# Who empties the first relation layer's output, who subtracts the weights' upper parts, and in which order the bases are combined, in a four-part graph network kernel

## The chip, the cores and the metric

One core of a Trainium2 chip runs the whole program in one launch. The metric is the device time in microseconds (us). TensorE multiplies, VectorE, ScalarE and GpSimd do elementwise work, and SyncE (SP) issues most transfers.

## The reference

A node table `x` of 625 x 512 fp32 goes through four residual graph networks (L0 to L3), each on `relu(layernorm(x))`. The change touches the last two. L2 has three layers; before them `h = relu(feat @ W_init.T)`:

```python
fwd_neigh = _mean_agg(h, src, dst, n) @ W_fwd[l].T
bwd_neigh = _mean_agg(h, dst, src, n) @ W_bwd[l].T
h = relu(concatenate((h, fwd_neigh, bwd_neigh), axis=1) @ W_self[l].T)
```

L3 is a relation network, called twice (basis1, then basis2, a ReLU between), with 2 relations and 30 bases of 512 x 512:

```python
w = einsum('rb,bio->rio', att, basis)
x_j = x[col]
for r in range(2):
    gate = sigmoid(x_j @ gate_w[r, :, 0])
    msgs.append(gate[:, None] * x_j @ w[r])
msg = where((edge_type == 0)[:, None], msgs[0], msgs[1])
return segment_sum(msg, row, num_segments=x.shape[0]) + x @ root + bias
```

## The kernel before

The 625 nodes are padded to 640 = 5 chunks of 128 (`NC` = 5) and the 512 columns are 4 chunks of 128 (`K4` = 4). The ten thousand edges have become dense 640 x 640 count matrices (`adj`, `meanf`, `meanb`), so that every aggregation is a product by TensorE. Each engine has its own program, written out by hand; the engines meet only at semaphores.

**PSUM slots.** A `Plan` numbers TensorE's outputs in the order of its program. From `aggT` on they go round four slots of 1024 columns, so each output needs the one four places back to have been taken (`plan.open`). The plan says which engine takes each stage: `act` is ScalarE, `dve` is VectorE. `s_by_act` and `s_by_dve` count their takes.

**Products in three parts.** In L2's layers and L3's outputs an fp32 operand is split into `upper` (rounded to fp32r by ScalarE) and `rest` (the difference), and three products are added: upper x upper, upper x rest, rest x upper. ScalarE takes a transposed output twice (L934 in full, L935 rounded), and GpSimd subtracts (L731, 640 columns each, four to a stage). For the weights ScalarE rounds (L952, three of 2048 columns) and GpSimd subtracts (L739). `s_rest` counts all of GpSimd's subtractions.

**The three layers of L2.** TensorE: F (4 outputs, L1534), B (4 outputs, L1534), then L{l} (5 outputs of 36 products, L1843), whose first output waits for the rests of h, F and the weights, and midway for those of B; then transposes of the new h (L1524). GpSimd's order is: rests of h, of F, of the three weights, of B. ScalarE starts the loads of the next layer's weights (three of 1 MB) when L{l} is taken.

**The basis combination.** VectorE adds 30 bases into each of two relations' weights, once for each call of L3 (layer 0 and 1): `acc` holds 128 x 2 x 2048, the input rows of a weight being split into 4 groups of 512 columns. SP loads each basis in two halves (512 KB, 128 x 1024) round three buffers; for each half VectorE does one instruction for each relation (L1398), so 60 half-bases and 120 instructions a layer. The two halves of a basis alternate. Behind layer 0's 60, SP stores `acc` to `rel_d`; VectorE waits for that store, clears `acc` again (L1387) and starts layer 1. VectorE does 6 half-bases of layer 1, then the layer norm statistics (which follow L2's last outputs), then the other 54. Layer 0's weights are loaded back from `rel_d`; layer 1's stay in `acc`.

**L3.** For each call TensorE does: transposes of the nodes (T{l}, L1524), gates (L1534), P{l}0 and P{l}1 (4 outputs each, L1534), which need ScalarE's gated nodes `gx` (L973), then O{l}: five outputs of 4 root products (L1871, fp32) and 24 products with the split weights (L1880). ScalarE rounds the relation weights into `rel_upper` (L980), GpSimd subtracts (L750, two of 2048 columns). O0 is taken by VectorE, which adds the bias (L1424) and then does one ReLU over all (L1426); only then TensorE transposes (T1). O1 is added to `xs` by VectorE (L1430), and SP stores the result. VectorE's program has the takes of O0 behind all of the combination:

```python
stats(5, xs, add_h)
combine(1, 1, NBASE // 3 - 1)
for m in range(NC):
    dve.wait_ge(s_job, plan.number("O0", m))
    dve.tensor_tensor(hn[:, m, :], plan.slot(ps, "O0", m)[:, 0:D], rows[:, 0, :], ALU.add)
dve.tensor_scalar(hn[:, :, :], hn[:, :, :], 0.0, None, ALU.max).then_inc(s_h3, 1)
```

## Time and profile before

| what | value |
|---|---|
| median of three runs | 1557.14 us (1555.56 to 1559.97) |
| profiled execution, its own time | 1553.38 us |
| its span | 1551.2 us |
| granted TensorE clock, mean | 0.905 |
| TensorE busy | 1249.1 us |
| VectorE busy | 948.7 us |
| GpSimd busy | 589.7 us |
| ScalarE busy | 340.4 us |

The span is the profiled execution from its first to its last instruction; all start times below count from its begin. Busy times are sums for an engine over the span. The granted clock is 1.0 at 2.4 GHz and 0.5 at 1.2 GHz. A number in brackets with an arrow, `[2.41 <-POOL wA_r L731]`, is idle time just before an instruction and what ended it. PE is TensorE, DVE VectorE, ACT ScalarE, POOL GpSimd.

### The profile page before, as it was taken

The numbers are of one execution on the slowest core, as the hardware profiler recorded it, in microseconds if no ns is written. First come the engines' busy times: TensorE is split into PE (matmuls) and PEld (weight loads), VectorE is DVE, ScalarE is ACT, GpSimd is POOL, SyncE is SP. The second block draws the span as 40 slices with busy tenths as digits, with TensorE's granted clock in tenths as the row PEclk, the third lists the DMA queues.
The fourth block names the chain that finished last, engine by engine and source line by source line (L and its number), as shares of the span: only waits on it lengthen the run. The fifth ranks groups of instructions, "written<-read, shape, count | busy, mean of one in ns | idle before, by whom it ended". The sixth has DMA issues, their size and how long they took to land.

```text
span 1551.2 us, 16638 instructions
## 1 busy us (share of the span) xinstructions
PE 1249.1 (81%) x5630; PEld 831.4 (54%) x5649; DVE 948.7 (61%) x1382; ACT 340.4 (22%) x493; POOL 589.7 (38%) x430
## 2 busy tenths in 40 slices
PE   4699488689975999997587767899999969903895
PEld 4454245445542775446277764467675755602564
DVE  7551588736546343430699934898998759996000
ACT  2202112221113221015311133232304143000410
POOL 5777777447733000002177600272706316100310
PEclk8799789799997999996899998999999979956898
DMA  6327488668630112002011120537365564673000
GB/s 224 79 74 236 145 292 304 223 197 252 188 94 1 42 41 70 1 32 59 12 41 41 37 112 0 190 109 260 106 198 195 164 248 128 202 221 98 0 0 33
DMA packets 79099, 191.91 MB, mean 124 GB/s; under 512 B 13182, under 2 KB 16219, under 8 KB 75460
## 3 DMA queue, kind: packets, MB, share of 16 engines
q1 hardware_dynamic: 57188, 119.48, 23.5%
q0 software_dynamic: 18928, 52.64, 12.0%
q10 hardware_dynamic: 2928, 19.01, 3.1%
q8 instruction: 40, 0.66, 0.2%
q14 instruction: 15, 0.12, 0.0%
HBM read 168.98 MB, written 22.03 MB: 123 GB/s over the span
## 4 chain that ended last, share of the span: by engine, by line
PE 46%; DVE 16%; POOL 13%; issue 11%; ACT 6%; DMA 5%; DVEq 1%; SPq 1%; ACTq 0%; POOLq 0%
PE ps L1534 10%; PE ps L1843 7%; DVE aux L1398 6%; POOL etab_d L676 5%; PE ps L1714 5%; PE ps L1704 4%; POOL work_r L739 3%; PE ps L1503 3%; PE ps L1645 3%; PE ps L1880 2%; PE ps L1683 2%; POOL aux L708 2%; PE ps L1524 2%; PE ps L1871 1%; DMA xs<-in_x 1%
## 5 line engine op out<-in xcount | busy, mean ns | idle before, releaser
L1398 DVE SCALAR_TENSOR_TENSOR aux<-att,attb,aux 128x1024 f32<-128x1024 f32 x160 | 251.3, 1630 | 15.1 <-DMA att<-in_L_gnn_basis 14.1
L1534 PE MATMUL ps<-wA,hn 128*128 128x512 f32 (+1 forms) x480 | 132.4, 438 | 5.9 <-issue 5.9
L1398 DVE SCALAR_TENSOR_TENSOR aux<-wA,attb,aux 128x1024 f32<-128x1024 f32 x80 | 133.1, 1703 | 5.1 <-DMA wA<-in_L_gnn_basis 5.0
L725 POOL DMA_INDIRECT fT<-u_d,dstx x84 | 101.1, 1204 | 79.8 <-DVE work L1349 40.8
L1289 DVE TENSOR_SCALAR work<-iota,srcf,flag 128x640 bf16<-128x640 f16 x168 | 63.2, 442 | 89.9 <-PE ps L1684 89.8
L676 POOL DMA_INDIRECT etab_d<-aux,edge x80 | 96.7, 1208 | 45.5 <-issue 44.3
L1534 PEld LDWEIGHTS ps<-wA,hn 128*128 128x128 f32 x480 | 73.4, 193 | 64.7 <-issue 64.7
L1645 PE MATMUL ps<-work,hT 128*128 128x512 f32 x168 | 91.9, 636 | 6.9 <-DVE work L1243 5.6
L1534 PE MATMUL ps<-aux,wA 128*128 128x512 f32 (+1 forms) x320 | 91.0, 448 | 7.0 <-issue 3.5
L1777 PE MATMUL ps<-work_r 128*128 128x256 f32 x280 | 70.5, 292 | 21.5 <-DVE wA_r L1356 21.5
L1871 PE MATMUL ps<-work,hT 128*128 128x512 f32 x80 | 37.9, 618 | 59.6 <-DVE hn L1424 59.6
L731 POOL TENSOR_TENSOR aux_r<-aux,hT_r 128x640 fp32r<-128x640 f32 x12 | 22.0, 1862 | 160.4 <-ACT hT_r L935 160.4
L1534 PEld LDWEIGHTS ps<-aux,wA 128*128 128x128 f32 x320 | 50.0, 196 | 47.8 <-issue 44.2
L1714 PE MATMUL ps<-wA,aux 128*128 128x512 f32 x160 | 73.1, 599 | 1.2 <-issue 1.2
L717 POOL MEMSET wA<- 36x32 f32 x1 | 0.1, 118 | 188.9 <-PE ps L1714 188.9
L1777 PE MATMUL ps<-wA_r,work_r 128*128 128x256 f32 x280 | 69.0, 286 | 0.0
L708 POOL DMA_INDIRECT aux<-v_d,srcx x56 | 60.4, 1078 | 21.0 <-issue 14.9
L1777 PEld LDWEIGHTS ps<-work_r 128*128 128x128 f32 x280 | 54.6, 195 | 24.5 <-DVE wA_r L1356 24.3
L1430 DVE TENSOR_TENSOR xs<-ps,xs 128x512 f32<-128x512 f32 x5 | 3.5, 692 | 101.4 <-PE ps L1880 101.4
L1601 PE MATMUL ps<-bT_r,hT_r 128*128 x84 | 44.7, 532 | 23.6 <-DVE work L1170 10.5
L1243 DVE TENSOR_TENSOR work<-aux,lg 128x512 f32<-128x512 f32 x56 | 38.9, 695 | 37.4 <-DMA aux<-v_d,srcx 19.1
L696 POOL DMA_INDIRECT aux<-q_d,srcx x56 | 53.0, 946 | 18.3 <-issue 16.1
(375 smaller groups left out, 2857.2 us busy)
## 6 DMA issues: line engine op xcount, KB each, us to landing
att<-in_L_gnn_basis SPq DMA_DIRECT2D x80, 512.0 KB, 4.0
wA<-in_L_gnn_basis SPq DMA_DIRECT2D x40, 512.0 KB, 4.0
work<-early_d ACTq DMA_DIRECT2D x9, 1024.0 KB, 10.6
wA<-in_L_gnn_W_self SPq DMA_DIRECT2D x6, 1024.0 KB, 12.1
early_d<-work SPq DMA_DIRECT2D x4, 1024.0 KB, 5.7
wA<-in_L_gnn_W SPq DMA_DIRECT2D x4, 1024.0 KB
wA<-in_L_gnn_W SPq DMA_DIRECT2D x8, 512.0 KB, 3.6
adj_d<-work SPq DMA_DIRECT2D x2, 1600.0 KB, 5.5
```

The source lines that it names most:

```text
L676: pool.indirect_dma_start(out=etab_d, out_offset=bass.IndirectOffsetOnAxis(ap=row[:, t:t + 1], axis=0), in_=etab[:, t, :], in_offset=None) ...
L708: pool.indirect_dma_start(out=ring[t % RING], out_offset=None, in_=v_d, in_offset=bass.IndirectOffsetOnAxis(ap=srcx[:, t:t + 1], axis=0)). ...
L725: pool.indirect_dma_start(out=ringu[:, t % 12, :], out_offset=None, in_=u_d, in_offset=bass.IndirectOffsetOnAxis(ap=dstx[:, t:t + 1], axis ...
L1289: last = dve.tensor_scalar(hotS[:, 4 * k + j, :], iota16[:, :], srcf[:, at], flag[:, r, at], ALU.is_equal, ALU.mult)
L1398: dve.scalar_tensor_tensor(acc[:, r, part], bas[u % 3], attb[:, l, bass.ds(i * 3 + (u // 2 + r * NBASE), 1)], acc[:, r, part], ALU.mult, A ...
L1534: last = pe.matmul(o[:, at:to], lhsT, rhs[:, at:to], start=n == 0, stop=n == len(pairs) - 1)
L1645: pe.matmul(ps[:, bass.ds(c * 512, D)], one, msg[:, j, :], start=False, stop=False, skip_group_check=True)\
L1704: last = pe.matmul(o, w, h[:, k, nodes], start=k == n == 0, stop=(k, n) == (K4 - 1, 2))
L1714: last = pe.matmul(plan.slot(ps, "ffn2", m), node(g1T, j, m), w2s[:, j, :], start=j == 0, stop=j == 15)
L1777: last = pe.matmul(ps[:, 512 * m:512 * m + NF], hotL[k][:, j, m * P:(m + 1) * P], part[:, 4 * k + j, :], start=False, stop=False)
L1843: last = pe.matmul(o, lhsT, rhs[:, k, :], start=j == k == n == 0, stop=(j, k, n) == (2, K4 - 1, 2))
L1871: pe.matmul(o, node(hT, k, m), root[l][:, k, :], start=k == 0, stop=False)
```

## The change

It has three parts.

1. **O0.** The plan gives O0 to ScalarE, which takes each of the five outputs with a ReLU. TensorE adds the bias: one product of a row of ones with the bias row opens each output. VectorE's additions, its ReLU and the semaphore `s_h3` go; T1 waits for the last take.
2. **The basis combination** goes by halves: all 30 first halves of a layer, then all 30 second halves. The first basis of each of these four runs is written by a multiplication (`tensor_scalar`), so `acc` isn't cleared any more. The first three bases of a run stand ahead of the loop, whose body has three half-bases (six before). SP stores each half of layer 0's weights when it is ready (1 MB each); VectorE's waits for these stores stand at the starts of the third and fourth run. VectorE now does 75 half-bases ahead of the statistics and 45 behind them.
3. **Weight rests.** VectorE does the nine subtractions of L2's weights, in three sets (after 9, 36 and 66 half-bases), and the two of layer 1's relation weights at the end of its combination; a new semaphore `s_w_rest` counts them. GpSimd keeps layer 0's relation weights and all rests of 640 columns. For layer 1, ScalarE rounds the relation weights between its takes of P10 and P11 (ahead of both before).

```diff
-    LATER += [..., (f"O{_l}", NC, "dve")]
+    LATER += [..., (f"O{_l}", NC, ("act", "dve")[_l])]
...
+            load_three(0)
+            for run in range(4):
+                load_bases(NBASE * run + 3, NBASE - 3)
+                if run < 3:
+                    load_three(NBASE * (run + 1))
+                if run < 2:
+                    sp.wait_ge(s_rel, run + 1)
+                    sp.dma_start(rel_d[:, :, 1024 * run:1024 * (run + 1)], acc[:, :, 1024 * run:1024 * (run + 1)]).then_inc(s_rel_out, 16)
...
-                for j in range(3):
-                    pool.wait_ge(s_w_upper, 3 * l + j + 1)
-                    pool.tensor_tensor(w_rest[j], w_all[j], w_upper[j], ALU.subtract).then_inc(s_rest, 1)
...
-            act.wait_ge(s_rel_out, 16)
+            act.wait_ge(s_rel_out, 32)
...
+                if l == 0:
+                    upper_of_rel()
+                take_split(f"P{l}0", p_all[0], t_upper[1])
+                if l == 1:
+                    upper_of_rel()
+                take_split(f"P{l}1", p_all[1], t_upper[2])
+                if l == 0:
+                    for m in range(NC):
+                        take("O0", m, hn[:, m, :], func=ACT.Relu)
...
+            def one_base(n, u, turn, first, before):
+                l, c, b = first // (2 * NBASE), first // NBASE % 2, first % NBASE + u
+                part = slice(1024 * c, 1024 * c + 1024)
+                dve.wait_ge(s_bas_in[u], turn * 16 + 16 * (first // 3 + 1))
+                for r in range(2):
+                    factor = attb[:, l, bass.ds(turn * 3 + (b + r * NBASE), 1)]
+                    if r == 0:
+                        dve.wait_ge(s_dve, turn * 3 + (before + u))
+                    elif u or first:
+                        dve.wait_ge(s_bas_used[(u - 1) % 3], turn + (first // 3 + (2 if u else 1)))
+                    if n == 0:
+                        ins = dve.tensor_scalar(acc[:, r, part], bas[u], factor, None, ALU.mult)
+                    else:
+                        ins = dve.scalar_tensor_tensor(acc[:, r, part], bas[u], factor, acc[:, r, part], ALU.mult, ALU.add)
+                    ins.then_inc((s_dve, s_bas_used[u])[r], 1)
...
-            combine(0, 0, NBASE // 3)
-            dve.wait_ge(s_rel_out, 16)
-            combine(1, 0, 1)
+            combine(0, 9)
+            rest_of_weights(0)
+            combine(9, 21)
+            combine(30, 6)
+            rest_of_weights(1)
+            combine(36, 24)
+            combine(60, 6)
+            rest_of_weights(2)
+            combine(66, 9)
...
             stats(5, xs, add_h)
-            combine(1, 1, NBASE // 3 - 1)
-            for m in range(NC):
-                dve.wait_ge(s_job, plan.number("O0", m))
-                dve.tensor_tensor(hn[:, m, :], plan.slot(ps, "O0", m)[:, 0:D], rows[:, 0, :], ALU.add).then_inc(s_by_dve, 1)
-            dve.wait_ge(s_by_dve, plan.by[:plan.number("O0", NC - 1)].count("dve"))
-            dve.tensor_scalar(hn[:, :, :], hn[:, :, :], 0.0, None, ALU.max).then_inc(s_h3, 1)
+            combine(75, 15)
+            combine(90, 30)
+            dve.wait_ge(s_w_upper, 3 * LAYERS + 2)
+            for r in range(2):
+                dve.tensor_tensor(rel_r[1][:, r], rel_w[1][:, r], rel_upper[:, r], ALU.subtract).then_inc(s_w_rest, 1)
...
-                pe.wait_ge(s_rest, 15 * l + 11)
+                pe.wait_ge(s_rest, 12 * l + 8)
+                pe.wait_ge(s_w_rest, 3 * l + 3)
...
+                    if l == 0:
+                        pe.matmul(o, ones[0:1, :], rows[0:1, 0, :], start=True, stop=False)
```

`rest_of_weights(l)` waits for each of ScalarE's three roundings and subtracts (128 x 2048, fp32 to fp32r).

## Rows read from the trace of the kernel before

**Rows 1.** The profile's page, part 1: busy us of each engine, share of the span.
```profile
PE 1249.1 (81%) x5630; PEld 831.4 (54%) x5649; DVE 948.7 (61%) x1382; ACT 340.4 (22%) x493; POOL 589.7 (38%) x430
```

**Rows 2.** Chain of waits, its end: start us, us, engine, line, count.
```profile
1414.37 2.48 DVE aux L1398 x2
1417.83 5.53 PE ps L1871 x8
1423.36 5.48 PE ps L1880 x24
1431.14 3.97 PE ps L1524 x20
...
1445.60 45.13 PE ps L1534 x160
```

**Rows 3.** Waits, 940 to 1551 us: who waited <- for whom: us, times, longest.
```profile
PE ps L1871 <- DVE hn L1424: 59.6, 1, 59.6
...
DVE aux L1398 <- DMA att<-in_L_gnn_basis: 14.1, 4, 6.0
...
DVE aux L1387 <- DMA rel_d<-aux: 8.5, 1, 8.5
...
PE ps L1843 <- POOL wA_r L731: 5.6, 3, 2.4
DVE aux L1398 <- DMA wA<-in_L_gnn_basis: 5.0, 1, 5.0
```

**Rows 4.** Windows: us, busy us (xcount) by engine, granted TensorE clock, DMA share, GB/s.
```profile
1358.30:1417.80 59.50, 0.00 (x0) 0.00 (x0) 59.25 (x51) 0.00 (x0) 0.00 (x0) 0.54 0.66 203
...
1490.70:1535.20 44.50, 44.49 (x161) 29.79 (x159) 2.77 (x4) 1.30 (x2) 1.54 (x1) 1.00 0.00 0
```

**Rows 5.** Timeline of TensorE: start us, us, operation, count, idle before and releaser.
```profile
1037.44 0.74 PE L1843 MATMUL ps<-work_r,bT_r 128*128 128x512 f32 x2 [2.41 <-POOL wA_r L731]
...
1073.83 2.40 PE L1524 MATMUL ps<-ident,hn 128*128 128x128 f32 x20 [0.69 <-ACT hn L882]
...
1127.36 0.74 PE L1843 MATMUL ps<-work_r,bT_r 128*128 128x512 f32 x2 [2.40 <-POOL wA_r L731]
...
1210.75 0.71 PE L1843 MATMUL ps<-work_r,hT_r 128*128 128x512 f32 x2
...
1349.22 3.59 PE L1871 MATMUL ps<-work,hT 128*128 128x512 f32 x8
```

**Rows 6.** Timeline of ScalarE in the three layers of weights.
```profile
1040.54 0.60 ACT L882 ACTIVATE hn<-ps 128x512 f32<-128x512 f32 x1 [9.63 <-PE ps L1843]
...
1132.02 0.60 ACT L882 ACTIVATE hn<-ps 128x512 f32<-128x512 f32 x1 [11.17 <-PE ps L1843]
...
1190.59 5.51 ACT L952 ACTIVATE work_r<-work 128x2048 fp32r<-128x2048 f32 x3
```

**Rows 7.** Timeline of GpSimd in the same stretch.
```profile
1088.47 1.53 POOL L731 TENSOR_TENSOR aux_r<-aux,fT_r 128x640 fp32r<-128x640 f32 x1 [3.38 <-ACT fT_r L935]
...
1192.73 16.43 POOL L739 TENSOR_TENSOR work_r<-work,work_r 128x2048 fp32r<-128x2048 f32 x3
```

**Rows 8.** Timeline of VectorE, 930 to 1340 us.
```profile
937.58 3.48 DVE L1371 TENSOR_TENSOR work<-aux 128x3200 f32<-128x3200 f32 x1
...
984.80 3.47 DVE L1387 MEMSET aux<- 128x4096 f32 x1 [0.80 <-issue]
988.71 4.87 DVE L1398 SCALAR_TENSOR_TENSOR aux<-att,attb,aux 128x1024 f32<-128x1024 f32 x4 [0.44 <-DVE aux L1387]
...
1101.95 11.02 DVE L1398 SCALAR_TENSOR_TENSOR aux<-wA,attb,aux 128x1024 f32<-128x1024 f32 x2
...
1190.09 14.70 DVE L1398 SCALAR_TENSOR_TENSOR aux<-att,attb,aux 128x1024 f32<-128x1024 f32 x4
...
1257.13 10.23 DVE L1398 SCALAR_TENSOR_TENSOR aux<-att,attb,aux 128x1024 f32<-128x1024 f32 x4 [0.28 <-issue]
...
1330.46 4.86 DVE L1398 SCALAR_TENSOR_TENSOR aux<-att,attb,aux 128x1024 f32<-128x1024 f32 x4
```

More of the change, by code:

```diff
@@ L507, in build @@
         s_gx = sem("s_gx")
[L508 removed]
+        s_w_rest = sem("s_w_rest")
         s_xb = sem("s_xb")
@@ L618, in _, with load_bases, load_three @@
             sp.dma_start(raw, a["L2_gnn_W_init"].rearrange("(k p) n -> p k n", p=P)).then_inc(s_rawin, 16)
-            for l in range(2):
+            def load_bases(first, count):
+                l, c, b = first // (2 * NBASE), first // NBASE % 2, first % NBASE
                 halves = a[f"L3_gnn_basis{l + 1}"].rearrange("b (c k p) n -> b c p k n", c=2, p=P)
-                with sp.Fori(0, NBASE // 3) as i:
-                    for u in range(6):
-                        sp.wait_ge(s_bas_used[u % 3], i * 2 + (l * 2 * NBASE // 3 + u // 3 + 1))
-                        sp.dma_start(bas[u % 3].rearrange("p (o k n) -> p o k n", o=1, k=2),
-                                     halves[bass.ds(i * 3 + u // 2, 1), u % 2].rearrange("o p k n -> p o k n")).then_inc(s_bas_in[u % 3], 16)
-                if l == 0:
-                    sp.wait_ge(s_rel, 1)
-                    sp.dma_start(rel_d, acc).then_inc(s_rel_out, 16)
+                with sp.Fori(0, count // 3) as i:
+                    for u in range(3):
+                        sp.wait_ge(s_bas_used[u], i + (first // 3 + 1))
+                        sp.dma_start(bas[u].rearrange("p (o k n) -> p o k n", o=1, k=2),
+                                     halves[bass.ds(i * 3 + (b + u), 1), c].rearrange("o p k n -> p o k n")).then_inc(s_bas_in[u], 16)
+            def load_three(first):
+                l, c, b = first // (2 * NBASE), first // NBASE % 2, first % NBASE
+                halves = a[f"L3_gnn_basis{l + 1}"].rearrange("b (c k p) n -> b c p k n", c=2, p=P)
+                for u in range(3):
+                    sp.wait_ge(s_bas_used[u], first // 3 + 1)
+                    sp.dma_start(bas[u].rearrange("p (k n) -> p k n", k=2), halves[b + u, c]).then_inc(s_bas_in[u], 16)
+            load_three(0)
[6 more added lines that the diff above has]
+                    sp.dma_start(rel_d[:, :, 1024 * run:1024 * (run + 1)], acc[:, :, 1024 * run:1024 * (run + 1)]).then_inc(s_rel_out, 16)
             sp.wait_ge(s_by_dve, plan.by.count("dve"))
@@ L746, in _ @@
             for l in range(2):
-                pool.wait_ge(s_w_upper, 3 * LAYERS + l + 1)
-                for r in range(2):
-                    pool.tensor_tensor(rel_r[l][:, r], rel_w[l][:, r], rel_upper[:, r], ALU.subtract).then_inc(s_rest, 1)
+                if l == 0:
+                    pool.wait_ge(s_w_upper, 3 * LAYERS + 1)
+                    for r in range(2):
+                        pool.tensor_tensor(rel_r[0][:, r], rel_w[0][:, r], rel_upper[:, r], ALU.subtract).then_inc(s_rest, 1)
                 for r in range(2):
@@ new lines, in combine @@
+            def combine(first, count):
+                if first % NBASE == 0:
+                    if first >= 2 * NBASE:
+                        dve.wait_ge(s_rel_out, 16 * (first // NBASE - 1))
+                    for u in range(3):
+                        one_base(u, u, 0, first, step.n)
+                    step.n += 3
+                    first, count = first + 3, count - 3
+                with dve.Fori(0, count // 3) as i:
+                    for u in range(3):
+                        one_base(1, u, i, first, step.n)
+                step.n += count
+                if (first + count) % NBASE == 0:
+                    dve.wait_ge(s_dve, step.n)
+                    dve.wait_ge(s_bas_used[2], (first + count) // 3 + 1)
@@ L1405, in combine, with rest_of_weights @@
                     dve.nop().then_inc(s_rel, 1)
+            def rest_of_weights(l):
+                for j in range(3):
+                    dve.wait_ge(s_w_upper, 3 * l + j + 1)
+                    dve.tensor_tensor(w_rest[j], w_all[j], w_upper[j], ALU.subtract).then_inc(s_w_rest, 1)
             dve.wait_ge(s_l3par, 8 * 16)
@@ L1854, in _ @@
                 else:
-                    pe.wait_ge(s_h3, 1)
+                    taken("O0", NC - 1)
                 turn_nodes(f"T{l}", hn)
@@ L1869, in _ @@
                     o = plan.slot(ps, f"O{l}", m)[:, 0:D]
+                    if l == 0:
+                        pe.matmul(o, ones[0:1, :], rows[0:1, 0, :], start=True, stop=False)
                     for k in range(K4):
[L1871 removed]
+                        pe.matmul(o, node(hT, k, m), root[l][:, k, :], start=k == l - 1, stop=False)
                     for r in range(2):
                         if m == 0:
[L1875 removed]
+                            pe.wait_ge(s_rest, 12 * LAYERS + 8 * l + 4 * r + 6)
+                            if l == 1:
+                                pe.wait_ge(s_w_rest, 3 * LAYERS + r + 1)
                         for k in range(K4):
```

39 lines of the change are left out of this document (8 added, 31 removed).

## The prediction

> **What bounds the kernel now.** The page first: TensorE is busy for 1249.1 us of a 1551.2 us span [rows 1], so somewhere it stands still for 300 us, and the question is which of those pauses the change touches. The chain of waits is read from its end. Its last stretch on VectorE is the basis combination (L1398), which ends at 1414.37 + 2.48 = 1416.8; straight behind it TensorE resumes the first relation layer's output at 1417.83 [rows 2]. The list of waits gives the size: TensorE at L1871 waited 59.6 us, in one piece, for VectorE's L1424 [rows 3]. The window over that piece shows TensorE at nothing, VectorE at 59.25 of 59.5 us and a granted clock of 0.54, so the lower level (1.2 GHz) for most of it [rows 4]. The reason is in the order of VectorE's program: the additions that empty the four PSUM slots of O0 stand behind the whole combination of the second layer's weights. TensorE has filled four slots when the window opens, at 1358.3, and can't open the fifth.
>
> The second place is the three layers of L2: TensorE waited 5.6 us in three pieces for GpSimd's last rest [rows 3], about 2.4 us in each of the first two [rows 5]; the third is what is left, 0.8 us. There GpSimd does three weight rests of 2048 columns in 16.43 us, ahead of the rests of B [rows 7].
>
> From 1490.7 on TensorE is full (44.49 of 44.50 us, [rows 4]) and 16.0 us of additions, store and end follow the 1535.2 at which that window closes.
>
> **The change, part by part: the path**
>
> *O0 taken by ScalarE.* The 59.6 us pause goes [rows 3]; ScalarE is idle there, and one take of 512 columns costs it 0.60 us [rows 6], against 8.9 us of TensorE's work for each output (44.5 / 5, [rows 4]). Three smaller gains come with it. The first eight root products behind the pause took 5.53 us [rows 2], 3.59 in the midst of work [rows 5]: 1.9. T1 began at 1431.14, 2.3 us behind the last product (1423.36 + 5.48, [rows 2]), with an addition and a Relu over 2560 columns by VectorE between; behind one ScalarE take the gap should be like the 0.69 ahead of the same transposes at 1073.83 [rows 5]: 1.6. Those 20 transposes took 3.97 [rows 2], 2.40 where TensorE had been busy before [rows 5]: 1.5. I count no gain for the gate products and P10, where ScalarE's gx makes TensorE wait in either kernel; at best 3 us.
>
> *Bias by TensorE.* Five products of 512 fp32 columns are added. Eight such in the midst of work take 3.59 us [rows 5], so 0.45 each: 2.2 us, all on the path. The bounds are 0 (overlap) and 0.69 each (5.53 / 8, [rows 2]), 3.5.
>
> *Weight rests by VectorE.* In layers 0 and 1 this returns 2.4 + 2.4 us of waiting. Behind the wait of layer 1 TensorE was also slow: from 1127.36 to ScalarE's take at 1132.02 are 4.66 us, for the same work from 1037.44 to 1040.54 3.10 [rows 5, 6]: 1.6 more, 6.4 in all at the end of layer 1. In layer 2 the new wait decides: TensorE wants the rests when B2 ends, before at 1210.75 [rows 5], now at 1210.75 − 6.4 = 1204.4. VectorE's date is worked out next.
>
> **VectorE's program.** An undisturbed combination instruction takes 4.86 / 4 = 1.2 us [rows 8], a half-base (two of them) 2.4. Beside GpSimd's weight rests two took 11.02 us [rows 8], 5.5 each: each of the nine GpSimd instructions holds one of VectorE's for 4.3 us more, 12.9 us a layer. That goes. A small rest of 640 columns (1.53 us, [rows 7]) also costs VectorE one such hold, 1.3 us by the spread of its rows; these stay. A subtraction of 2048 columns by VectorE is not in the trace. The nearest rows are 3200 columns in 3.48 us [rows 8], which gives 2.2 by proportion and 3.5 as upper bound when alone, and 5.5 when held by GpSimd. I take 2.3 (proportion and a fixed part), 7.1 a layer with its waits. By the Trainium skill, VectorE: DVE Perf Modes, section on the TRN2 errata, an fp32 operation from SBUF needs 58 cycles and one a column at 0.96 GHz, 2.19 us here as an estimate; nine subtractions would then differ by 1 us from mine, and the path not at all.
>
> Before, VectorE began its 58th half-base at 1190.09 (six instructions then remained of layer 0's 120, [rows 8]). The new program must have 66 done before the third set of rests: nine more, 9 × 2.4 = 21.5. Taken off: the 3.47 us memset and the 0.44 behind it [rows 8], 3.9; the holds of layers 0 and 1, 25.8; and 3.3 for six instructions at the starts of runs that no longer read the accumulator (taken at half of 1.2; bounds none and all). Added: 2 × 7.1 for the rests already done and 1.3 for one more hold. That is 1190.1 + 21.5 − 3.9 − 25.8 − 3.3 + 14.2 + 1.3 = 1194.1. ScalarE's uppers, before at 1190.59 to 1196.1 [rows 6], are then ready. The rests and two holds take 7.1 + 2.6: done at 1203.8, TensorE at 1204.4. So it's a tie. The store of half the weights now meets the layer loads in layer 1 (waits for basis transfers are 14.1 + 5.0 us today, [rows 3]), and every microsecond of lateness counts one for one. Of the 6.4 + 0.8 gained I take 5; bounds −3 (ten late) and 7.2.
>
> *Column halves.* They move the first store ahead by some 70 us, so the 8.5 us wait for rel_d [rows 3] goes. Each instruction now depends on the one two before it instead of four; between them lies one of 1.2 us, so I cost it at nothing, and the cover is that instruction.
>
> VectorE's end: before, the combination resumed behind the statistics at 1257.13 [rows 8] and 54 half-bases remained, done at 1416.8. Of these 159.7 us, the first 36 instructions took 1330.46 − 1257.13 = 73.3 where 43 are needed: 30 us of holds and one transfer wait, all kept. Now 45 remain: 1257.1 − 5 + 159.7 − 21.5 − 1.2 (two instructions at a start) + 5.2 (four P10 rests that now fall beside it) = 1394.
>
> **Does that date matter?** TensorE: O0's fourth output began at 1349.22 [rows 5], so its first at 1322.5; it starts 5 earlier, is done 44.5 + 2.2 later, at 1364.2; T1 at 1364.9; P10 14.5 − 1.5 later, at 1377.9 (1445.60 − 1431.14, [rows 2]); P10 and P11 done 45.1 later, 1423.0. ScalarE takes the upper half of the weights behind P10's four takes, at about 1401; VectorE's 1394 is ready for it. The rests by VectorE must be there at 1423.0 + 3.6 (root products). With 3.7 for the upper (two times 5.51 / 3, [rows 6]) and 2.3 for the first rest, VectorE may end as late as 1420.6. There are 26 us of cover. Once it's gone the span is VectorE's end + 64 (upper, P11's four takes and rests behind it, five outputs, 16.0).
>
> **Sum:** 59.6 + 1.9 + 1.6 + 1.5 − 2.2 + 5 = 67.4 us. The profiled run, 1553.38 us with span 1551.2, would come to 1486.0 with span 1483.8. The median of the runs shown is 1557.14, 3.8 above it; on that scale 1489.7.
>
> **The rivals**
>
> *Rests late in the layers.* For: the tie above, and the two-input subtractions can be held by GpSimd's B rests as L1398 is. Against: B's rests come 5.4 us apart, not in a row. If each subtraction took the 5.5 us of a held instruction, every set would cost 9.6 more; layer 1 has about that to spare, layer 2 not: about 19 late, 1557.1 − 67.4 + 19 = 1509.
>
> *VectorE becomes the end.* If nothing of the holds came back and its program ended where it does, plus 25 us for eleven subtractions: 1442 + 64 = 1506 span, 1512. Against: GpSimd's nine instructions, which made the holds, are gone.
>
> *Slower: the dependency two instructions back.* If each combination instruction waited for its own engine's semaphore as the first one behind the memset did (0.44 us, [rows 8]), the 132 instructions before layer 2's rests and the 88 after the statistics would bring VectorE's end to 1394 + 220 × 0.44 = 1491 and the span to 1555. The kernel is slower once this wait exceeds (1551.2 − 64 − 1394) / 220 = 0.42 us. Against: in today's program each waits too, on one further back, and starts 1.2 us apart. The Trainium skill, VectorE: DVE Perf Modes, section The DRAIN you can't avoid, says that the next operation starts only when the pipeline is empty and that a semaphore costs nothing extra; by that rule this rival is nothing and the time stays 1489.7. The trace bears it out for a distance of four only.
>
> *The pause only moves.* TensorE could meet a second wait for VectorE before O1, of up to the old 59.6. The 26 us of cover speak against it; it's the second rival's mechanism and counted there.
>
> **Chances.** Forecast 0.80, late rests 0.08, VectorE as the end 0.08, slower 0.03, some other kind 0.01. The forecast's own terms run from 67.4 + 2.2 + 3 + 1 = 74 gained (1483; 1479 at the lowest run) to 67.4 − 8 − 1.3 (1499). To leave out no more than 2 in 10 with the rivals at 1509 and 1512, the range is 1479 to 1508. What a measurement of this kernel can tell from no change is 0.3%, 4.7 us. Faster by more than that 0.96, within it 0.01, slower 0.03.
>
> **What would show it.** After: no TensorE wait of more than 1 us at L1871's first layer; TensorE busy without a break of over 5 us from O0 to the last output; weight rests of about 2.3 us on VectorE, no instruction of L1398 above 3 us in the layers; the third set done within 5 us of B2's end; VectorE's last combination near 1394, before P10's last take; rel_d waited for by nobody. It's wrong if a wait of tens of microseconds stands ahead of O1 or L2, or if the combination's pace rises above 1.2 us.

## The result, and the profile after

The changed kernel takes 1494.2 us (median of 8 runs, 1489.6 to 1496.6); the kernel before, run beside it, takes 1557.9 (8 runs, 1550.8 to 1560.0). The ratio is 0.960, with a 95% interval of 0.958 to 0.962: 63.7 us gained where 67.4 were forecast, and 4.5 us above the forecast time. The profiled run took 1490.1 us, with a span of 1488.4. Busy time of each engine, from the page's part 1, against [rows 1]:

```profile
PE 1244.5 (84%) x5640; PEld 824.8 (55%) x5659; DVE 921.9 (62%) x1385; ACT 342.9 (23%) x498; POOL 537.3 (36%) x419
```

TensorE does the same work in a shorter span. GpSimd gave up eleven subtractions of 2048 columns (its thirteen took 68.9 us, the two that are left take 10.2) and is busy for only 52 us less, as its rests of 640 columns take 11 us longer. VectorE took the eleven on, for 29 us, and is still busy for 27 us less: its combination takes 44 us less, since GpSimd's long subtractions no longer hold it, and the two clearings and the additions of O0 are gone.

**The pause.** The chain of waits from O0 to the last output, against [rows 2]:

```profile
1318.31 1.05 PE ps L1915 x2
1319.36 3.63 PE ps L1917 x8
1322.99 5.48 PE ps L1928 x24
1328.47 1.05 PE ps L1915 x2
...
1363.59 5.48 PE ps L1928 x24
1369.10 0.61 ACT hn L895
1369.75 0.78 PE ps L1567 x5
...
1379.66 3.18 ACT wA L986 x5
1382.89 45.04 PE ps L1577 x160
1427.93 3.44 PE ps L1917 x8
```

The chain from O0 on has no VectorE in it. O0's five outputs follow one another; T1 begins 0.68 us behind the last product (1363.59 + 5.48 to 1369.75) and P10 13.8 us behind it, where it was 16.8 before (1423.36 + 5.48 to 1445.60, [rows 2]). The windows say the same, with the engines in the order TensorE, its weight loads, VectorE, ScalarE, GpSimd, and the granted clock behind them; the last two answer to [rows 4]:

```profile
1199.00:1206.00 7.00, 0.11 (x1) 0.00 (x0) 7.00 (x4) 1.30 (x2) 3.26 (x1) 0.69 0.28 75
1206.00:1211.50 5.50, 5.47 (x13) 4.34 (x14) 5.50 (x5) 0.00 (x0) 0.00 (x0) 0.50 0.29 91
...
1319.00:1369.10 50.10, 50.06 (x169) 30.90 (x168) 49.96 (x42) 3.04 (x7) 1.56 (x1) 1.00 0.63 210
...
1427.90:1472.40 44.50, 44.48 (x161) 29.80 (x159) 2.77 (x4) 1.30 (x2) 1.53 (x1) 1.00 0.00 0
```

In O0 (third line) TensorE and VectorE are now full side by side at the full clock. The first two lines show what is new: a hole of 7 us in front of the output stage of L2's third layer, and 5.5 us at half the clock behind it.

**The hole.** The waits from 940 us to the end (who waited <- for whom: us, times, longest), against [rows 3]:

```profile
DVE aux L1419 <- DMA att<-in_L_gnn_basis: 24.1, 5, 7.4
...
DVE aux_r L1469 <- ACT work_r L994: 19.9, 1, 19.9
DVE xs L1460 <- ACT hn L895: 18.5, 3, 6.9
...
PE ps L1887 <- issue: 6.9, 1, 6.9
...
DVE aux L1419 <- DMA wA<-in_L_gnn_basis: 1.8, 1, 1.8
```

The waits of 59.6 and 5.6 us are gone, and so is the 8.5 for rel_d; VectorE's waits for basis transfers grew from 19.1 us to 25.9. A wait of 6.9 us stands at L1887; the profile says "issue", so it found no releaser. VectorE's timeline names it (start, us, operation, count, idle before and releaser), against [rows 8]:

```profile
975.69 3.49 DVE L1402 TENSOR_TENSOR wA<-work,fT 128x3200 f32<-128x3200 f32 x1
979.72 1.42 DVE L1417 TENSOR_SCALAR aux<-att,attb 128x1024 f32<-128x1024 f32 x2 [0.54 <-DMA att<-in_L_gnn_basis]
...
993.29 6.15 DVE L1419 SCALAR_TENSOR_TENSOR aux<-att,attb,aux 128x1024 f32<-128x1024 f32 x4 [7.36 <-DMA att<-in_L_gnn_basis]
...
1011.51 6.68 DVE L1443 TENSOR_TENSOR work_r<-work,work_r 128x2048 fp32r<-128x2048 f32 x3
...
1197.91 8.02 DVE L1443 TENSOR_TENSOR work_r<-work,work_r 128x2048 fp32r<-128x2048 f32 x3
...
1384.02 4.86 DVE L1419 SCALAR_TENSOR_TENSOR aux<-att,attb,aux 128x1024 f32<-128x1024 f32 x4
1388.80 2.47 DVE L1419 SCALAR_TENSOR_TENSOR aux<-wA,attb,aux 128x1024 f32<-128x1024 f32 x2
```

The third set of weight rests ends at 1197.91 + 8.02 = 1205.9, and TensorE goes on at 1206.03. The longest of VectorE's waits on the way there stands at the top: 7.36 us in front of 993.29, for the fourth half-base. SP issued its transfer at 981.33, as the first of these two:

```profile
981.33 2.77 SPq L628 DMA_DIRECT2D att<-in_L_gnn_basis  x2
```

**A common point of reference.** The last VectorE instruction in front of the changed stretch (L1402, the first row of VectorE's timeline above) starts at 975.69 here and at 980.51 in the profile of before, though the program up to it is the same. Over all profiles of this study it starts between 974.7 and 985.7. So 4.8 us of the difference in span were not made by the change in this one pair. Below, "the stretch" is the span less this start: 570.7 us before, 512.7 after (58.0 gained), 516.0 in a second profile of the changed kernel (54.7 gained). Dates of the changed kernel are put on the clock of before by adding 4.8.

### The profile page after: what moved, and what is told of

It reads as the page before. It is cut to its first block, busy times and chain, and to the rows that moved or that the text cites. A ratio compares the mean times of both kernels' runs of the same rounds, so it can differ in the third digit from the quotient of the medians.

```text
span 1488.4 us, 16796 instructions
## 1 busy us (share of the span) xinstructions
PE 1244.5 (84%) x5640; PEld 824.8 (55%) x5659; DVE 921.9 (62%) x1385; ACT 342.9 (23%) x498; POOL 537.3 (36%) x419
## 3 DMA queue, kind: packets, MB, share of 16 engines
q1 hardware_dynamic: 57588, 119.48, 24.2%
## 4 chain that ended last, share of the span: by engine, by line
PE 58%; POOL 11%; issue 9%; DVE 9%; ACT 6%; DMA 4%; SPq 1%; DVEq 1%; ACTq 0%; POOLq 0%
PE ps L1577 18%; PE ps L1887 8%; POOL etab_d L692 5%; PE ps L1757 5%; PE ps L1747 4%; PE ps L1928 4%; PE ps L1688 3%; PE ps L1546 3%; PE ps L1917 2%; POOL aux L712 2%; POOL fT L712 2%; PE ps L1726 2%; PE ps L1567 2%; PE ps L1806 1%; DMA xs<-in_x 1%
## 5 line engine op out<-in xcount | busy, mean ns | idle before, releaser
L1419 DVE SCALAR_TENSOR_TENSOR aux<-att,attb,aux 128x1024 f32<-128x1024 f32 x152 | 221.6, 1514 | 24.5 <-DMA att<-in_L_gnn_basis 24.1
L1419 DVE SCALAR_TENSOR_TENSOR aux<-wA,attb,aux 128x1024 f32<-128x1024 f32 x80 | 111.8, 1436 | 1.9 <-DMA wA<-in_L_gnn_basis 1.8
L1688 PE MATMUL ps<-work,hT 128*128 128x512 f32 x168 | 91.7, 636 | 5.0 <-DVE work L1265 4.5
L1644 PE MATMUL ps<-bT_r,hT_r 128*128 x84 | 42.4, 505 | 25.7 <-DVE work L1192 11.0
L1887 PE MATMUL ps<-work_r,aux_r 128*128 128x512 f32 x150 | 59.3, 395 | 0.0
L1546 PE MATMUL ps<-wA 128*128 128x512 f32 x128 | 57.6, 601 | 0.7 <-ACT wA L811 0.7
```

Source lines behind the costliest of these rows:

```text
L1419: ins = dve.scalar_tensor_tensor(acc[:, r, part], bas[u], factor, acc[:, r, part], ALU.mult, ALU.add)
L1546: last = pe.matmul(to, w[:, o, k * P:(k + 1) * P], early_s[part >= SORTING][:, o, :], start=o == 0, stop=o == K4 - 1)
L1688: pe.matmul(ps[:, bass.ds(c * 512, D)], one, msg[:, j, :], start=False, stop=False, skip_group_check=True)\
L1887: last = pe.matmul(o, lhsT, rhs[:, k, :], start=j == k == n == 0, stop=(j, k, n) == (2, K4 - 1, 2))
```

## Experiments

Kernels 1 to 4 ran beside the kernel before at 1554.1 us, 5 to 8 beside it at 1554.0, 9 to 12 beside it at 1555.1.

**1. Only O0 by ScalarE, with its bias product.** From the kernel before:

```diff
-... (f"O{_l}", NC, "dve")]
+... (f"O{_l}", NC, ("act", "dve")[_l])]
...
+                if l == 0:
+                    for m in range(NC):
+                        take("O0", m, hn[:, m, :], func=ACT.Relu)
...
-                    pe.wait_ge(s_h3, 1)
+                    taken("O0", NC - 1)
...
+                    if l == 0:
+                        pe.matmul(o, ones[0:1, :], rows[0:1, 0, :], start=True, stop=False)
```

> The kernel before with one part alone: O0 taken by ScalarE, bias by TensorE. Theory: the 59.6 us pause goes, but the combination still ends near 1417 to 1422 (four P10 rests fall beside it), and ScalarE has to round layer 1's relation weights ahead of P10's takes, so TensorE waits again before P11. Then P11, O1 and the tail follow the combination's end by 3.7 + 22 + 44.5 + 16 us: span near 1510, median near 1516, 42 us below before. Rival (the pause was the whole cost, the other parts are ornament): the same as the changed kernel, 1494. Rival (the gain comes from the combination): no more than 10 us below before.

Measured: 1508.5 us (1508.3 to 1511.7), ratio 0.972 (0.970 to 0.974). The chain at the end of the combination:

```profile
1414.57 2.48 DVE aux L1400 x2
...
1417.23 3.62 ACT work_r L979
...
1422.17 23.57 PE ps L1531 x80
1445.74 3.44 PE ps L1870 x8
```

The pause of 59.6 us became one of 11.4, for ScalarE's fT_r, P10's first take. VectorE ends at 1417.05, where it ended before (1416.8, [rows 2]); ScalarE rounds the second layer's weights behind it, P10's takes come behind that, and P11's 80 records and O1 behind the takes. So O0 alone is worth 45.6 us: the pause goes, and a shorter one opens where the same date is needed next. The mechanism was as expected, the median 7.5 us lower: from VectorE's end to O1 the chain needs 28.7 us (1417.05 to 1445.74), 3 more than the 25.7 expected, but the combination ended no later than before, and the median is 2.3 us above the profiled span, not 6. The change proper has that rounding behind P10's takes instead of ahead of them; no kernel here changes that order alone.

**2. The same, and the weight rests by VectorE** (the order of the halves and the clearing as before). From kernel 1:

```diff
-                for j in range(3):
-                    pool.wait_ge(s_w_upper, 3 * l + j + 1)
-                    pool.tensor_tensor(w_rest[j], w_all[j], w_upper[j], ALU.subtract).then_inc(s_rest, 1)
...
-            combine(0, 0, NBASE // 3)
+            combine(0, 0, 1)
+            rest_of_weights(0)
+            combine(0, 1, 5)
+            rest_of_weights(1)
+            combine(0, 6, 4)
+            rest_of_weights(2)
```

> The kernel before with O0 as above and the nine weight rests on VectorE (after 6, 36 and 60 half-bases), the combination alternating as before and 66 half-bases ahead of the statistics. Theory: VectorE gets the holds back, but ahead of the statistics it can only turn them into idle time, since 54 half-bases stay behind; its end moves by no more than L2's, 3 to 7 us: median 1508 to 1513. TensorE's waits for rests in the three layers are gone (three sets ready in time). Rival (VectorE's holds were what counted): near 1494.

Measured: 1500.0 us (1497.2 to 1500.9), ratio 0.965 (0.963 to 0.967), 8.5 below kernel 1 and 8 below the lower end of what was expected. As expected, the combination's end moves little: against the common point it is 5.2 us sooner than in kernel 1, and the stretch is 4.4 us shorter. TensorE waits before an output stage of L2 once, in the second layer, for 2.5 us, where no wait was expected. This form has 66 half-bases before the statistics, so VectorE then stands idle there for 24.2 us; the change has nine more ahead of them, and 18.5 us idle. From here to the changed kernel are 5.8 us (1500.0 to 1494.2). They belong to the order by halves, the nine half-bases, ScalarE's order and the rests of layer 1's relation weights together; no run separates these.

**3. The changed kernel with O0 back on VectorE**, at the end of its program:

```diff
+            for m in range(NC):
+                dve.wait_ge(s_job, plan.number("O0", m))
+                dve.tensor_tensor(hn[:, m, :], plan.slot(ps, "O0", m)[:, 0:D], rows[:, 0, :], ALU.add).then_inc(s_by_dve, 1)
+            dve.wait_ge(s_by_dve, plan.by[:plan.number("O0", NC - 1)].count("dve"))
+            dve.tensor_scalar(hn[:, :, :], hn[:, :, :], 0.0, None, ALU.max).then_inc(s_h3, 1)
...
-                        pe.matmul(o, ones[0:1, :], rows[0:1, 0, :], start=True, stop=False)
```

> The changed kernel with one part undone: O0 is taken by VectorE behind the whole combination, bias and ReLU there. Theory: TensorE waits from about 1358 until the combination's end near 1391; then O0's last output, T1, P1 and O1 follow: span near 1525, median near 1531, 37 us above the changed kernel and 27 below before. Rival (the change's gain is O0 alone): as before, 1557.

Measured: 1532.3 us (1526.5 to 1535.2), ratio 0.986 (0.984 to 0.989). The pause is back, less what VectorE now ends earlier:

```profile
PE ps L1918 <- DVE hn L1467: 38.0, 1, 38.0
```

So the rest of the change without O0 is worth 22 us, and O0 on top of it 38.

**4. The bias as a product over the full height**, an identity matrix times the bias rows, which every partition holds:

```diff
-                        pe.matmul(o, ones[0:1, :], rows[0:1, 0, :], start=True, stop=False)
+                        pe.matmul(o, ident[:, :], rows[:, 0, :], start=True, stop=False)
```

> The changed kernel with the bias added by a product of full height (identity by the bias on all 128 partitions) instead of one row of ones. Each of O0's outputs took 10.16 us against 8.89 before, 1.27 for the bias. Theory: 0.86 of it is the product itself (four root products take 3.43, so one is two passes of 0.43) and 0.4 belongs to the one-row form, whose weight load is not overlapped: 2 us less in all, 1492. Rival (the form doesn't matter): 1494, an output still 10.16.

Measured: 1492.9 us (1485.8 to 1494.4), ratio 0.961 (0.959 to 0.963). The chain, to be laid beside the first rows of that after:

```profile
1317.70 0.86 PE ps L1915 x2
1318.56 3.43 PE ps L1917 x8
1321.99 5.46 PE ps L1928 x24
1327.45 0.86 PE ps L1915 x2
1328.31 3.43 PE ps L1917 x8
```

Outputs are 9.75 us apart instead of 10.16 (8.89 without a bias product): a product costs 0.86 us in this form and 1.27 in the one-row form, 2.0 us over the five. The medians differ by 1.3, which the runs alone would not settle; the chain does.

**5. The changed kernel once more**, beside the next three, as the measure for them.

> The changed kernel itself, beside the next three on one chip: 1494 if nothing differs between chips. Its profile is a second look at the stretch ahead of 975 us, which is the same program in both kernels and was 4.8 us shorter in the changed kernel's first profile.

Measured: 1494.7 us (1488.6 to 1501.7), ratio 0.961 (0.957 to 0.964). The wait before L2's third output stage is there again, 9.1 us long.

**6. The third set of rests six half-bases sooner**:

```diff
             rest_of_weights(1)
             combine(36, 24)
-            combine(60, 6)
             rest_of_weights(2)
-            combine(66, 9)
+            combine(60, 15)
```

> The changed kernel with the third set of weight rests moved ahead of six half-bases (after 60, not 66). In its profile TensorE stood 6.9 us ahead of L2's third output stage and then ran slowly for 3.0 more. Theory: VectorE's lateness there is the whole of it; the set then ends near 1188 and TensorE wants it at 1199: 9.9 us less, 1484. The combination's end may move by 1 to 2 us and doesn't show. Rival (the wait is for something else, such as GpSimd's rests or the weights' rounding): 1494.

Measured: 1487.3 us (1483.1 to 1491.0), ratio 0.957 (0.954 to 0.960). The chain in L2's third layer:

```profile
1156.95 43.28 PE ps L1576 x160
1200.24 40.85 PE ps L1886 x180
```

B2's products and the output stage are one piece without a hole. The stage takes 40.85 us where the changed kernel needed 43.82 for it behind its hole; the second window above shows why, 5.5 us at a granted clock of 0.50. From the common point to the end of L2 it is 264.3 us against 274.2: 9.9 less, 6.9 of wait and 3.0 of slow clock. The medians show 7.5 (1494.7 to 1487.3): behind L2 this profile is 1.7 us longer than that of the changed kernel, though nothing there was changed. VectorE's timeline shows what the earlier place costs, a wait of 0.73 us for ScalarE's rounding:

```profile
1181.77 8.57 DVE L1443 TENSOR_TENSOR work_r<-work,work_r 128x2048 fp32r<-128x2048 f32 x3 [0.73 <-ACT work_r L965]
```

**7. Both, the earlier set and the full-height bias.**

> The last one and the bias by a product of full height: the two are at different places of one chain, so they should add: 9.9 + 2.0 less than the changed kernel, 1482.

Measured: 1483.8 us (1479.7 to 1486.6), ratio 0.954 (0.951 to 0.957). The stretch is 499.1 us, the shortest of all. 1482 was expected.

**8. The earlier set, and no bias product at all:** VectorE takes O0 between groups of its last run, and the Relu is done by ScalarE in its copies of T1 and gx.

```diff
+            combine(90, 6)
+            take_o0(0)
+            combine(96, 3)
+            take_o0(1)
...
-                        last = act.activation(gx[:, r, m, :], hn[:, m, :], ACT.Copy, scale=gate[:, m, r:r + 1])
+                        last = act.activation(gx[:, r, m, :], hn[:, m, :], (ACT.Copy, ACT.Relu)[l], scale=gate[:, m, r:r + 1])
```

> Third set of rests after 60, and no bias product at all: VectorE takes O0 with the bias, between groups of three to six half-bases of the last run, and the ReLU is done by ScalarE where it copies the transposed nodes and where it scales by the gates. Theory: what counted was that O0 isn't taken behind the combination, not which engine takes it; TensorE gets back the 1.27 us of each output: 9.9 + 6.3 less than the changed kernel, 1478, if each take finds VectorE free within the 8.9 us of an output. Rival (VectorE is bound by its groups of up to 14 us, each slot comes late and TensorE waits): as many us more as the takes are late, up to 1490.

Measured: 1483.0 us (1478.0 to 1486.2), ratio 0.954 (0.951 to 0.957), the same as kernel 7 and 5 us above the 1478 expected. The stretch is 501.5. Outputs are 8.89 us apart again, but TensorE's timeline shows what the fixed places in VectorE's program cost:

```profile
1356.55 1.75 PE L1578 MATMUL ps<-ident,hn 128*128 128x128 f32 x7 [2.58 <-DVE hn L1466]
```

T1 begins 2.6 us behind O0's last product, 1.9 later than in kernel 7, as VectorE's take stood behind a group of the combination. From T1 to P10 are 15.3 us instead of 11.6, at a granted clock of 0.55 in the gates (1362 to 1375 us), and P10 and P11 take 1.0 more. So the 4.3 us that the five full-height products cost in kernel 7 are lost again, and 2.4 with them.

**9. The changed kernel with the weight rests back on GpSimd:**

```diff
+                for j in range(3):
+                    pool.wait_ge(s_w_upper, 3 * l + j + 1)
+                    pool.tensor_tensor(w_rest[j], w_all[j], w_upper[j], ALU.subtract).then_inc(s_w_rest, 1)
...
-            rest_of_weights(0)
...
-            rest_of_weights(1)
...
-            rest_of_weights(2)
```

> The changed kernel with one part undone: GpSimd does the nine weight rests of L2 again, ahead of B's rests. Theory: VectorE's holds come back (12.9 us a layer) and its subtractions go (6.7 to 8.0 a layer), about 16 us later at the statistics, where it waited 18.5 us for ScalarE anyway; so its end doesn't move. TensorE waits as before (2.4, 2.4 and 0.8 us) in place of the 6.9 us and 3.0 of slow running in the third layer. Same as the changed kernel, 1493. Rival (the rests by VectorE are a gain of the 5 us that was forecast for the layers, or more): 1499 or above.

Measured: 1498.9 us (1496.8 to 1503.0), ratio 0.966 (0.963 to 0.968). The hold is back on VectorE, first beside the second layer's rests and then beside the third's:

```profile
1101.71 18.05 DVE L1422 SCALAR_TENSOR_TENSOR aux<-att,attb,aux 128x1024 f32<-128x1024 f32 x4 [0.83 <-DMA att<-in_L_gnn_basis]
...
1200.97 9.62 DVE L1420 TENSOR_SCALAR aux<-att,attb 128x1024 f32<-128x1024 f32 x2 [0.23 <-DVE aux L1422]
```

Four instructions take 18.05 us instead of 4.86. TensorE waits for GpSimd in the output stages (who waited <- for whom: us, times, longest), longer than the 5.6 expected:

```profile
PE ps L1887 <- POOL wA_r L747: 7.6, 3, 3.3
```

VectorE's idle time beside the statistics falls from 18.5 us to 2.2: it is later, but not yet too late. The layers of L2 take 276.0 us against 274.2 and 277.5 in the changed kernel's two profiles, and the stretch is 515.6 against 512.7 and 516.0. So neither expectation is met cleanly: by the profiles VectorE's rests are worth between nothing and 3 us, by the medians 4.7 against kernel 10, which ran beside the same kernel before. So they pay about 5 us at most where the change put them; the exact size stays open. Placed six half-bases sooner (kernel 6), the same rests are worth 7.5 to 10 more.

**10. The changed kernel with the clearing of the accumulator put back** (it clears what the first instruction overwrites):

```diff
             dve.wait_ge(s_l3par, 8 * 16)
...
+            step(dve.memset(acc, 0.0))
             combine(0, 9)
```

> The changed kernel with the old clearing of the accumulator put back ahead of the first half-base, 3.5 us of VectorE. In the changed kernel's profile VectorE started 3.9 us sooner than before and then waited 7.4 us for its fourth half-base, whose transfer was issued beside the loads of the layer's weights. Theory: the start was bound by those transfers, so the clearing is absorbed by that wait (3.5 instead of 7.4) and the third set of rests ends when it did: 1494. Rival (each microsecond of VectorE ahead of the third set counts): 3.9 us more, 1498.

Measured: 1494.2 us (1492.3 to 1498.2), ratio 0.963 (0.960 to 0.965), as without it. VectorE's timeline at the start of the combination:

```profile
983.11 3.47 DVE L1448 MEMSET aux<- 128x4096 f32 x1 [0.80 <-issue]
...
995.97 6.16 DVE L1419 SCALAR_TENSOR_TENSOR aux<-att,attb,aux 128x1024 f32<-128x1024 f32 x4 [1.77 <-DMA att<-in_L_gnn_basis]
```

With the clearing the wait for the fourth half-base is 1.77 us, without it 7.36. Against the common point the fourth half-base begins 17.2 us in with the clearing, and 17.6 without. So the 3.9 us of the missing memset went into a wait for the same transfer. The third set of rests begins 219.6 us behind the common point here, 222.2 and 225.4 in the changed kernel's two profiles: VectorE's waits for transfers up to that set are 14.2 us here and 20.0 in the first of those, so later transfers move its date as well.

**11. VectorE 29.7 us later.** 36 clearings of a dead tile (0.825 us each) ahead of the last 30 half-bases:

```diff
             combine(75, 15)
+            scratch = lg[:, :, :].rearrange("p t h -> p (t h)")
+            for n in range(36):
+                step(dve.memset(scratch, 0.0))
             combine(90, 30)
```

> The changed kernel with about 25 us of added work on VectorE (36 clearings of an unused tile of 128 x 672) behind the third run of half-bases, in the last stretch ahead of its end. Theory: the combination's end at 1391 has 33 us of cover until TensorE would want layer 1's rests, so nothing changes: 1494. Rival (VectorE's end still sets the time): 25 more, 1519.

Measured: 1497.8 us (1495.0 to 1500.1), ratio 0.964 (0.961 to 0.967). ScalarE's timeline at the end of the combination, and the chain at O1's first output with TensorE's only wait there:

```profile
1424.91 3.62 ACT L994 ACTIVATE work_r<-aux 128x4096 fp32r<-128x4096 f32 x1 [10.73 <-DVEq L1438]
```

```profile
1440.97 3.01 PE ps L1931 x12
```

```profile
PE ps L1931 <- POOL wA_r L747: 0.3, 1, 0.3
```

ScalarE now waits 10.7 us for VectorE, yet the stretch is 512.8 us, as undisturbed. From the end of L2 it is 240.5 us against 238.5: of 29.7 us, at most 2 are paid (3.6 by the medians, against kernel 10). 1.4 of the 2 lie ahead of O0's first product, and the only wait of TensorE that goes back to VectorE is the 0.3 us: it ends 16.1 us behind the combination's end (1424.84), at the second half of O1's first output. So this delay just uses the cover up.

**12. VectorE 66.0 us later**, the same with 80 clearings:

```diff
...
+            for n in range(80):
+                step(dve.memset(scratch, 0.0))
```

> The same with 80 clearings, about 56 us. Theory: the cover is used up and the rest counts one for one: end of the combination near 1447, and the span is that end + 64, so 1511, median near 1517, 23 above the changed kernel.

Measured: 1537.9 us (1534.3 to 1539.6), ratio 0.990 (0.987 to 0.993). ScalarE's rounding, the chain behind it, and TensorE's wait in it:

```profile
1462.43 3.62 ACT L994 ACTIVATE work_r<-aux 128x4096 fp32r<-128x4096 f32 x1 [46.96 <-DVEq L1438]
```

```profile
...
1466.75 3.54 POOL att_r L747
1470.29 3.58 POOL wA_r L747
...
1478.43 5.49 PE ps L1931 x12
1483.91 3.56 PE ps L1920 x8
```

```profile
1478.43 0.79 PE L1931 MATMUL ps<-work_r,bT_r 128*128 128x512 f32 x1 [3.17 <-POOL wA_r L747]
```

The stretch is 553.9 us, 41.2 longer for 66.0 of delay, so 24.8 are covered; with kernel 11, 25 to 28. The expectation missed by 21 us: VectorE's end is at 1462.35, not 1447 (the clearings took 66 us, not the 56 it assumed, and the common part of this profile is 5.9 us longer), and the span is that end + 73, not + 64. The 64 was 3.7 + 44.5 + 16.0, the rounding, O1's five outputs and the tail; GpSimd's rests had no time in it. Measured are 16.1 us from VectorE's end to the second half of O1's first output (1478.43), as in kernel 11, and 57.1 from there. What holds GpSimd is in the grouped rows of its rests, P10's first three, in this kernel (shortest, median and longest in ns, first and last start):

```profile
L747 POOL TENSOR_TENSOR wA_r<-wA,fT_r x3: 1533/1537/64425, 1399.3 to 1465.2; 128x640 fp32r<-128x640 f32 x3
```

One rest of 640 columns took 64.4 us. It started at 1399.33, beside the combination, and ended at 1463.8, 1.4 us behind the combination's last instruction. All other rests of P10 and P11 queued behind it, two of them at 3.5 us each beside VectorE's own subtractions, and the second half of O1's first output waited for the last. In kernel 11 the same rest took 28.2 us, from 1398.04 to 1426.2, again 1.4 behind the combination's end (1424.84).

## Why the prediction was right, and where not

**The pause: right.** All 59.6 us went, and O0 runs without a break. Kernels 1 and 3 show it from both sides: O0 on ScalarE gains 45.6 us alone, and taking it back out of the change costs 38.

**The small gains behind the pause: right.** The first root products take 3.63 us in place of 5.53; T1's gap, 2.3 us before, is 0.68; from O0's last product to P10 there are 2.9 us less than before, where the gap and the transposes together were forecast to give 3.1.

**VectorE's end: right, partly by offsetting terms.** The last combination instruction ends at 1391.3, on the clock of before 1396.1; forecast 1394. The third set of rests came 8.6 us late, but the statistics then waited for ScalarE and TensorE in either case, so VectorE resumed behind them 6.7 us later than forecast, as late as the layers. It ended only 2.1 late, since the 5.2 us booked for four rests of P10 beside the combination weren't paid: TensorE was so late that the first of them began behind the combination's end.

**The cover: the number held by luck.** Forecast were 26 us; kernels 11 and 12 give 25 to 28, and beyond it a microsecond costs a microsecond, and the lower clock behind the wait some more. But two errors cancel. P10 began at 1387.7 on the clock of before, 9.8 us later than forecast; with the measured dates the forecast's own rule (root products done at 1431.4, less 3.7 for the upper and 2.3 for the first rest, less 1391.3) gives 34. The rule left out that GpSimd's rest of P10 is held until VectorE is done and that the others queue behind it: TensorE's second half of O1's first output starts 16.1 us behind VectorE's end in both kernels, and as it is wanted at 1433.9 in the changed kernel, VectorE may end as late as 1417.8, which is 26.5 us of cover. The constant beyond the cover was wrong for the same reason, 73 instead of 64. The rivals in which VectorE becomes the end, or the pause only moves, fail with this; kernel 1 shows the second of them, at 11.4 us, where VectorE's end and the order of ScalarE's program are left as they were.

**The rival "slower by the dependency": refuted.** Four combination instructions still take 4.86 us, 1.2 each, with a dependency two back. The Trainium skill, VectorE: DVE Perf Modes, section The DRAIN you can't avoid, says that a semaphore adds nothing to the emptying of the pipeline; the trace now agrees for a distance of two as well.

**The bias: the step was mis-sized, 2.2 us forecast and 6.35 measured.** The failed step is "Eight such in the midst of work take 3.59 us [rows 5], so 0.45 each". The trace writes each fp32 product of 512 columns as two instructions; the x8 of [rows 5] is four products, and one costs 0.86. Both bounds, 0 and 3.5 in all, missed it. The chain could have told: 24 instructions at L1880 are four accumulation steps of three products for two relations, one record each, but eight at L1871 stand for four steps of one product (K4 is 4). Another 0.41 each is the one-row form (kernel 4).

**The layers of L2: the step that failed most.** Forecast was a tie, 5 us gained "of the 6.4 + 0.8"; measured are 1.7 us lost (274.2 from the common point against 272.4), so this step missed by 6.7. Its parts, one by one. TensorE's side held: at the end of layer 1 it was 7.1 us ahead of before, forecast 6.4, and it wanted the rests at 1199.1, on the clock of before 1203.9, forecast 1204.4. The sets themselves held: nine take 22.7 us, 2.5 each, the third set with its holds 8.0 where 9.7 were planned. What failed is VectorE's start of the third set: 1202.7 on the clock of before, where 1194.1 was worked out. The sum took the waits for basis transfers as before, 13.1 us up to that set; they were 20.0. Of the 8.6 us of lateness 6.9 are these, and 7.36 us, more than all of the 6.9, is the one new wait ahead of the fourth half-base. The sum booked the memset as 3.9 us gained, but with three buffers the fourth half-base can only be loaded when the first is free (its transfer was issued at 981.3), and it then took 12 us to land, at 993.3, beside three weight loads of 1024 KB for the layers on ScalarE's queue, issued 2.1 us before it. In the kernel before it was issued 7.3 us behind those loads and was there within 6, so VectorE didn't wait. Against the common point the fourth half-base began 16.8 us in before, and 17.6 after: VectorE reached that point sooner and waited longer. Kernel 10 shows it: with the memset back, the wait shrinks by 5.6 us and the time is the same. That a sooner transfer alone would have brought the third set in time is argued from these sums; no run has one, and later waits for transfers might have taken part of it.

**Late rests were the rival that came**, at about half its price. Its mechanism was put down to held subtractions; those were not held much (2.5 us each instead of the rival's 5.5), the waits for transfers were longer. Its price was worked out at 19 us; TensorE stood still for 6.9, and the lower clock behind that cost 3.0 more. Kernel 6 removes exactly this, by order alone: six half-bases moved behind the set.

**The sum.** In the stretch 58.0 us were gained (54.7 in the second profile), 67.4 forecast. The differences are 6.7 (layers) and 4.15 (bias), less 1.4 gained elsewhere behind L2, 1.1 of it between L2's end and O0's first product. The profiled run misses its forecast of 1486.0 by only 4.1, because the common part came out 4.8 us shorter in this one profile than in that of before, and a sum over the changed stretch can't forecast that. How it was in the other executions no run shows, but the 63.7 us between the medians are also on the high side: beside kernel 5 the same two kernels are 59.3 apart (1554.0 and 1494.7). The range held the time; the centre owes part of its nearness to luck.

**The price of a subtraction** (2.3 us) held: the shortest took 2.28. The Trainium skill gives two forms in VectorE: DVE Perf Modes, section on the TRN2 errata. The one used beside the prediction, 58 cycles and one a column, makes 2.19 us as an estimate; the other, its fit for an fp32 tensor_tensor of 151 cycles and one a column, makes 2.29, and the trace goes with that.

## What to carry to other kernels

Work taken off an engine is gained only up to the next thing it waits for: before booking a removed instruction, look for the transfer that the engine meets next and ask what date that has of itself. When a date agrees with its forecast, check the dates that it was made of as well: here a cover of 26 us came out right from two errors of 8. Where two dates come out within a few microseconds of each other, the order should leave a margin, as late costs twice (the wait, and the clock behind it), while six half-bases too early cost 0.73 us. Count what one product is in records before dividing a row by its count.

## What the runs showed of the hardware

- A one-row fp32 product of 512 columns costs 1.27 us in the stream, a full-height one 0.86. The weight-load timeline of the changed kernel shows where the extra lies: the next load starts 0.94 us behind the one-row product's last, together with the next product, where full-height loads follow every 0.43.

```profile
1328.40 0.29 PEld L1915 LDWEIGHTS ps<-rows,ones 1*128 1x128 f32 x2 [0.35 <-issue]
1329.45 0.30 PEld L1917 LDWEIGHTS ps<-work,hT 128*128 128x128 f32 x2 [0.76 <-issue]
```

- VectorE and GpSimd hold each other, and either may be the one that waits. Beside GpSimd's rests of 2048 columns a combination instruction takes 5.5 us instead of 1.2 (11.02 for two, [rows 8]). Beside VectorE's subtractions, GpSimd's rests of 640 columns take 3.1 to 3.6 instead of 1.53, and one, at 1011.1 in the changed kernel, was held through a whole set of three and took 8.5. And beside an unbroken stream of combination instructions at their full pace one such rest took 28.2 us in kernel 11 and 64.4 in kernel 12, until the stream ended; elsewhere in the same kernels it came through in 2.5 and cost VectorE one hold. What decides between the two was not found.
- The hold takes a tensor_scalar too, which has one tensor input: 4.8 us each in kernel 9, 0.71 alone (the first pair after the common point of the changed kernel, 1.42 for two). The Trainium skill, SBUF — State Buffer, section Who interferes with whom, says that a tensor_scalar can enter a mode that uses the port pair shared with GpSimd; the row agrees.
- The first 980 us, the same program in every kernel here, end anywhere within 11 us. A comparison of two profiles needs a common point of reference, and single spans do not settle 5 us.
